# Reordering the drain of the last attention, the router products and one weight split, and adding idle products in a transformer of four layers

### What is the reference?

```python
x = x + tanh(g_xattn[0]) * lowrank_attention(layernorm(x), ctx)            # layer 0
x = x + tanh(g_ffn[0])   * moe_silu(layernorm(x))          # 8 experts, top 2, and 2 shared
x = x + tanh(g_xattn[1]) * attention_16_heads(layernorm(x), ctx, mask)     # layer 1
x = x + tanh(g_ffn[1])   * moe_of_specialists(layernorm(x))
x = x + tanh(g_xattn[2]) * (layernorm(x) @ W1 + mean(ctx) @ W2 + b)        # layer 2
x = x + tanh(g_ffn[2])   * fp4_gated_mlp(layernorm(x))
x = x + tanh(g_xattn[3]) * attention_16_heads(layernorm(x), ctx, mask)     # layer 3
x = x + tanh(g_ffn[3])   * moe_relu(layernorm(x))          # 8 experts, top 2

# moe_of_specialists: router logits = ln(x) @ router_w (128 x 8), softmax, top 2
h1 = gelu(nx @ up_W[e] + up_b[e])                          # 128 -> 512
e in (0, 4): h2 = gelu(ln(h1 @ spec0_W + spec0_b))         # 512 -> 512
e in (1, 5): h2 = ln(gelu(h1 @ spec1a_W + ..) @ spec1b_W + ..)
e in (2, 6): h2 = gelu(h1 @ spec2_W + ..)
e in (3, 7): h2 = h1
y += gate[e] * (h2 @ down_W[e] + down_b[e])                # 512 -> 128
```

### What was edited?

Five edits. (1) In the drain of layer 3's attention, VectorE computes the variances of the first half in iteration 32, behind the last group's difference, and no longer in iteration 31 ahead of it; ScalarE normalises that half in iteration 33, behind the copies that fall due in iterations 32 and 33, and no longer in iteration 31. (2) The 8-column router products of layers 1 and 3 are issued by halves of the tokens, with other products between the halves. (3) For experts 3 and 7 of layer 1, the first weight strip of the next expert is split ahead of the expert's second half (and so ahead of a weighted sum on GpSimd); expert 7 has no next expert. (4) Eight idle 512-column products are issued into the ring bank ahead of the wait of the second half's turn of expert 0 in layer 1. (5) A variable m replaces the constant 1, with the same value in every case.

```diff
--- before.py
+++ after.py
@@ -100,7 +100,7 @@
     route = lambda layer: [dict(kind="route", k=k) for k in range(26)
                            if not (layer == 0 and k >= 22 or layer == 3 and k in (2, 3))]
     second = [dict(kind="second")]
-    scores = [dict(kind="scores")]
+    scores = [dict(kind="scores", h=h) for h in range(2)]
 
     def dealt(items, more, per):
 
@@ -174,7 +174,7 @@
     down = lambda e, h: down_of(1, e, h, h + 2)
     o = order[1]
     u, s = up(0, 0), group("spec0", 1, 0, 0, TH)
-    o += u[0:3] + chain("late_scale") + u[3:4] + chain("late_stats", "late_norm") + s[0:2] + second + s[2:3] + scores
+    o += u[0:3] + chain("late_scale") + u[3:4] + chain("late_stats", "late_norm") + s[0:1] + scores[:1] + s[1:2] + second + s[2:3] + scores[1:]
     wq = [dict(kind="quantise", layer=1, i=i, k=k) for i in range(7) for k in range(9)]
     for e in range(E):
         spec = lambda kind, h, n, **m: group(kind, 1, e, h, n, **m)
@@ -195,9 +195,10 @@
             o += k[0:1]
             u, k = dealt(weave(spec("spec0", 1, TH), spec("turn", 0, 4, buf=2, hi="act"), new[4:]), k[1:], 2)
             o += u
-            u, k = dealt(nxt[:1] + weave(spec("turn", 1, 4, buf=3, hi="act"), down(e, 0), nxt[1:2]), k, 1)
+            m = 1 if e == 0 else 1
+            u, k = dealt(nxt[:m] + weave(spec("turn", 1, 4, buf=3, hi="act"), down(e, 0), nxt[m:m + 1]), k, 1)
             o += u + k
-            o += weave(nxt[2:], down(e, 1))
+            o += weave(nxt[m + 1:], down(e, 1))
         elif e % 4 == 1:
             o += weave(spec("spec1a", 0, 2, buf=2, hi="act"), up(e, 1), new[:3])
             o += weave(spec("spec1b", 0, TH), spec("spec1a", 1, 2, buf=3, hi="act"), new[3:])
@@ -209,7 +210,7 @@
             o += weave(spec("spec2", 1, 4, buf=3, hi="act"), down(e, 0), new[2:])
             o += weave(nxt, down(e, 1))
         else:
-            o += weave(up(e, 1), new)
+            o += new[:1] + weave(up(e, 1), new[1:])
             o += down(e, 0)
             o += weave(nxt, down(e, 1))
 
@@ -240,7 +241,7 @@
     turned = [piece("wgt", 3, 0, k, 0) for k in range(2)] + [piece("spread", 3, *x[n], 0) for n in range(2)]
     u, v, w, d = up3(0), up3(1), up3(2), down3(0)
     o += chain("o_turn", "o_copy") + u[0:1] + chain("o_up", "o_sum") + u[1:3] + chain("o_scale") + u[3:4] + chain("z_copy", "z_low")
-    o += v[0:3] + r[0:1] + v[3:4] + w[0:1] + chain("z_turn") + d[0:2] + scores + w[1:2] + r[1:2] + w[2:4] + d[2:4]
+    o += v[0:3] + r[0:1] + v[3:4] + w[0:1] + chain("z_turn") + d[0:2] + scores[:1] + w[1:3] + scores[1:] + r[1:2] + w[3:4] + d[2:4]
 
     u, v = up3(3), down3(1)
     a, r = dealt(weave(u, v), r[2:], 2)
@@ -929,7 +930,7 @@
                         s.activation(group(PB, g), group(SUB, g), ACT.Exp, scale=scale).then_inc(exp_done, 1)
                     if first and i == 26:
                         heads_turned(0)
-                    if first and i == 31:
+                    if first and i == B * NG + 1:
                         scaled(8, 0, X, XN)
                     if first and i == B * NG + 5:
                         turned(7, split=True, halves=(0,), bank=PS[5])
@@ -1351,7 +1352,7 @@
                     projection_added(0)
                 elif i == 30:
                     moments(0, X)
-                elif i == 31:
+                elif i == 32:
                     variances(8, 0)
                 elif i == B * NG + 8:
                     low_of_xt(2, (0,))
@@ -1675,12 +1676,13 @@
             def normed(n, buf):
                 return lambda i: buf[:, i, :], lambda i: pe.wait_ge(xn_ready, TH * NORM_STEP[n, i // TH] + i % TH + 1)
 
-            def logits(n, w, k, bank=PS[4]):
-                for t in range(B):
+            def logits(n, w, k, bank=PS[4], halves=range(2)):
+                for t in [TH * h + t for h in halves for t in range(TH)]:
                     if t % TH == 0:
                         pe.wait_ge(xt_ready, 2 * k + t // TH + 1)
                     last = mm(bank[:, t * E:(t + 1) * E], XT[:, t * S:(t + 1) * S], w)
-                last.then_inc(logit_full, 1)
+                if 1 in halves:
+                    last.then_inc(logit_full, 1)
 
             def mixture(n, layer, first_xtl):
                 start = ORDER[layer][0]["job"]
@@ -1725,10 +1727,10 @@
                         continue
                     if kind == "scores":
                         if layer == 1:
-                            logits(n, RW1[:, :], 3)
+                            logits(n, RW1[:, :], 3, halves=(s["h"],))
                         else:
                             pe.wait_ge(xth_ready, first_xtl + 2)
-                            logits(n, RW3[:, :], 7, PS[5])
+                            logits(n, RW3[:, :], 7, PS[5], (s["h"],))
                         continue
                     e, h, i, j, u = s["e"], s["h"], s["i"], s["job"], s["unit"]
                     x = (XTh[:, h * HALF:(h + 1) * HALF], XTl[:, h * HALF:(h + 1) * HALF])
@@ -1807,6 +1809,8 @@
                     elif kind == "turn":
                         if i == 0:
 
+                            if e == 0 and h == 1:
+                                keep_clock(8, ring(j))
                             pe.wait_ge(dve_freed, max(m["dve"] for m in ORDER[1] if m["kind"] in ("spec0", "spec1b")
                                                       and m["e"] == e and m["h"] == h))
                         o = ring(j)
```

### Where does the old version spend its time?

One profiled execution on the slowest core, in us unless ns is written; L12 is line 12 of the kernel. 1 busy time (PEld: TensorE's weight loads), 2 busy tenths in 40 slices (PEclk: granted clock), 3 DMA queues, 4 the chain that ended last, 5 costly groups with the idle time before them and its releaser, 6 DMA issues.

```text
span 694.2 us, 10228 instructions
## 1 busy us (share of the span) xinstructions
PE 645.5 (93%) x3585; PEld 469.7 (68%) x3599; DVE 463.7 (67%) x1082; ACT 440.9 (64%) x826; POOL 181.4 (26%) x217
## 2 busy tenths in 40 slices
PE   5889999999998999998999999998889998989997
PEld 2679996566666766776677667865556665757775
DVE  3586675687658376378667685376976763767775
ACT  5576454977567748676458486555346855978773
POOL 3433000631232141232431512032013500004521
PEclk9999999999999999999999999999999999999999
DMA  5220002030002010202020020010000300000001
GB/s 143 55 74 23 1 1 77 1 93 1 1 15 76 4 43 0 77 1 91 17 76 1 28 64 2 0 49 0 2 1 1 112 13 0 1 1 30 1 1 30
DMA packets 27361, 20.98 MB, mean 30 GB/s; under 512 B 5409, under 2 KB 22571, under 8 KB 27311
## 3 DMA queue, kind: packets, MB, share of 16 engines
q1 hardware_dynamic: 26591, 20.29, 9.6%
q10 hardware_dynamic: 720, 0.04, 0.1%
HBM read 19.80 MB, written 0.52 MB: 29 GB/s over the span
## 4 chain that ended last, share of the span: by engine, by line
PE 65%; ACT 14%; DVE 14%; issue 4%; POOL 2%; DMA 1%; SPq 0%; DVEq 0%; POOLq 0%; ACTq 0%
PE PS L1637 56%; ACT PS L905 4%; PE PS L1905 3%; ACT H1h L903 2%; ACT H2h L903 2%; PE PS L1762 2%; ACT XN L807 2%; DVE H2l L1282 2%; DVE H1l L1282 1%; PE PS L1927 1%; POOL RSTD L687 1%; ACT ATT L791 1%; PE PS L1815 1%; PE PS L1658 1%; ACT WH L791 1%
## 5 line engine op out<-in xcount | busy, mean ns | idle before, releaser
L1282 DVE TENSOR_TENSOR H2l<-PS,H2h 128x512 fp32r<-128x512 f32 x104 | 70.8, 689 | 70.3 <-ACT PS L905 69.1
L695 POOL TENSOR_TENSOR WL<-RAW,WH 128x512 fp32r<-128x512 f32 (+2 forms) x76 | 86.1, 1149 | 107.6 <-ACT WH L791 107.4
L1282 DVE TENSOR_TENSOR H1l<-PS,H1h 128x512 fp32r<-128x512 f32 x80 | 54.3, 689 | 29.9 <-ACT PS L905 29.1
L713 POOL TENSOR_TENSOR XT<-XT,YW 128x512 f32<-128x512 f32 x24 | 31.0, 1292 | 142.0 <-DVE YW L1219 141.8
L687 POOL TENSOR_TENSOR RSTD<-VE,MHALF 128x4 f32<-128x4 f32 x18 | 19.5, 1086 | 173.4 <-DVE VE L1109 137.7
L791 ACT ACTIVATE ATT<-PS 77x512 f32<-77x512 f32 (+6 forms) x92 | 46.8, 532 | 27.3 <-PE PS L1905 11.5
L1637 PE MATMUL PS<-H1h,WH 128*128 128x512 f32 x146 | 60.7, 416 | 2.3 <-DVE H1l L1282 2.3
L1637 PE MATMUL PS<-MB,identb 128*128 128x512 bf16 (+1 forms) x228 | 57.3, 372 | 2.0 <-DVE H1l L1282 0.8
L1637 PE MATMUL PS<-H1l,WH 128*128 128x512 f32 x146 | 57.5, 394 | 0.0
L1637 PE MATMUL PS<-H1h,WL 128*128 128x512 f32 x146 | 57.3, 393 | 0.0
L1637 PE MATMUL PS<-XTh,WH 128*128 128x512 f32 x128 | 52.9, 413 | 2.8 <-POOL WL L695 2.0
(11 more groups left out here) (267 smaller groups left out, 1593.0 us busy)
## 6 DMA issues: line engine op xcount, KB each, us to landing
RAW<-in_L_ffn_spec_W SPq DMA_DIRECT2D x4, 1024.0 KB, 5.5
RAW<-in_L_ffn_w SPq DMA_DIRECT2D x16, 256.0 KB, 3.0
RAW<-in_L_ffn_up_W SPq DMA_DIRECT2D x8, 256.0 KB, 2.6
RAW<-in_L_ffn_down_W SPq DMA_DIRECT2D x8, 256.0 KB, 3.2
RAW<-in_L_ffn_spec1a_W SPq DMA_DIRECT2D x2, 512.0 KB, 4.1
RAW<-in_L_ffn_spec1b_W SPq DMA_DIRECT2D x2, 512.0 KB, 5.7
RAW<-in_L_ffn_wg SPq DMA_DIRECT2D x4, 176.0 KB, 2.8
RAW<-in_L_ffn_wu SPq DMA_DIRECT2D x4, 176.0 KB, 3.0
```

The source lines that it names most:

```text
L695: g.tensor_tensor(lo, RAW[0:r["rows"], r["raw"] + s["c0"]:r["raw"] + s["c1"]], hi.bitcast(fp32), ALU.subtract).then_inc(lo_done, 1)
L713: g.tensor_tensor(y, y, YW[:, (d % 2) * HALF:(d % 2 + 1) * HALF], ALU.add).then_inc(y_added, 1)
L1282: v.tensor_tensor(lo, full, hi.bitcast(fp32), ALU.subtract).then_inc(split_done, 1)
```

### How long did it take before?

| what | value |
|---|---|
| time, median of 3 runs (lowest to highest) | 693.09 us (692.53 to 696.05) |
| the profiled execution, its own time | 695.96 us |
| its span | 694.2 us |
| TensorE matmul busy | 645.5 us (93%) |
| VectorE busy | 463.7 us (67%) |
| ScalarE busy | 440.9 us (64%) |
| GpSimd busy | 181.4 us (26%) |
| granted TensorE clock, mean of the core | 0.984 |
| chain that ended last | PE 65%, ACT 14%, DVE 14%, issue 4%, POOL 2% |

### What did the forecast say?

TensorE, busy for 93% of the span, sets the time; its few waits and low-clock stretches can be won. Terms of 3.3 + 3.3 + 1.7 + 0.9 + 0.3 = 9.5 us, 8.5 us kept, give 684.6 us, range 680.5 to 689.0.

### What happened to the run time?

Change in run time: -1.2%.

The changed kernel takes 686.61 us (median of 4 runs, 686.27 to 687.12). The kernel before, timed beside it, takes 694.32 us (692.53 to 696.05). The ratio is 0.9882, with a 95% interval of 0.9858 to 0.9907, so the change saves 7.7 us between the medians, and 6.5 to 9.9 us by the interval. The prediction counted from 693.09 us, the median of the three runs of the kernel before that were on record then.

The account below looks back on a forecast made before the run.

Parts of the forecast that it names:

- normalisation behind the copies, in the drain of the last attention: Layer 3's drain: with copies first, the 1.89 us wait and part of the low clock behind it go, 3.3 us.
- variances behind the last difference: Same drain: the last exponential comes about 0.5 us earlier, counted within the drain's 3.3 us.
- weight strip split ahead of the sum: Layer 1: TensorE's 2.0 us wait for GpSimd and 1.7 us of low clock go, less some ScalarE delay: 3.3 us.
- eight idle products ahead of the second turn: Layer 1, expert 0: the 2.50 us wait stays, but the clock (0.54 over 3.7 us) should hold, 1.7 us won.
- router products by halves, layer 1: Layer 1: the half moved ahead of the second norm's transposes fills a short wait, 0.3 us.
- router products by halves, layer 3: Layer 3: splitting may or may not prevent a clock of 0.53 for 3.5 us, worth 1.6 us; counted as 0.9 us.
- The 1.0 us held back: Whole kernel: TensorE may meet its producers a little earlier elsewhere, so 8.5 us of the 9.5 us sum was kept.

### Why was the prediction right, and where its terms were off?

The change made the kernel 7.7 us faster between the medians (694.32 to 686.61 us, ratio 0.9882). The prediction was 684.6 us with a range of 680.5 to 689.0 us: the 693.09 us of the first three runs, less 8.5 us of a sum of 9.5 us. The measured time lies in the range, and the saving is 0.8 us less than forecast; the rest of the 2.0 us between 684.6 and 686.61 us is the base, which came out at 694.32 us. Each part was also read from the two profiles as the time between the same two instructions:

| part of the change | forecast | measured |
|---|---|---|
| normalisation behind the copies, in the drain of the last attention | 3.3 us | 3.6 us |
| variances behind the last difference | part of the above | 0 |
| weight strip split ahead of the sum | 3.3 us | 2.6 us |
| eight idle products ahead of the second turn | 1.7 us | 1.4 us |
| router products by halves, layer 1 | 0.3 us | 0.6 us |
| router products by halves, layer 3 | 0.9 us | -0.15 us |
| sum | 9.5 us | 8.1 us |

That the total came so close is partly luck. Three terms were too large (strip by 0.7, idle products by 0.3, layer 3's router by 1.05 us) and two too small (drain and layer 1's router, by 0.3 us each). The 1.0 us held back was for TensorE meeting its producers earlier; this did happen, behind the strip and behind layer 3's router products, but it had no place in the sum.

**The main cause is ScalarE's order in the drain.** ScalarE works through its list in order. It waited 0.47 us for GpSimd and then normalised the first half for 1.65 us, ahead of a copy that the last group's transposes needed, and TensorE stood idle for 1.89 us. With the normalisation moved behind the copies and nothing else changed, the drain became 3.6 us shorter (14.33 to 10.70 us), and the kernel took 689.84 us against 695.36 us. Of these 5.5 us between medians the edit explains the 3.6 us; in the two profiles, which differ by 6.8 us, 3.0 us more is low clock in code that the edit doesn't touch, there in one execution and not in the other. The normalised half wasn't missed, as forecast, but by little: in that kernel it was ready at 571.96 us and its transposes started at 572.11 us (568.76 and 569.38 us in the changed kernel). With eight idle products in the wait and all orders left alone, the drain became 1.6 us shorter. So the gain is 2.0 us of wait and 1.6 us of clock, for behind the wait TensorE had a granted clock of 0.66 over 5 us.

**VectorE's half of that move did nothing.** The prediction let the last exponential come 0.5 us earlier, with the variances behind the last difference, and put the last transposes at 572.4 us on the time line of before. They came 1.56 us behind the transposes of the group before, which on that time line start at 571.43 us, so at 573.0 us. With ScalarE's move alone the distance is 1.55 us and the gain the same. Once the copy is early, TensorE's own products ahead of the transposes set their start, and half a microsecond on the exponential lies off the path.

**The strip gave 2.6 us of the 3.7 us that wait and clock seemed worth.** The prediction took off 0.4 us for ScalarE's earlier copy. In truth TensorE, running earlier and at full clock, met VectorE's low parts 8 to 10 us further on and waited for 0.35 and 0.28 us where it had not waited before. With the strip split earlier and nothing else changed it is the same 2.6 us, with waits of 0.37 and 0.28 us; 0.4 to 0.5 us of what is missing can't be assigned. With the wait only filled by idle products, 1.5 us were won and no new wait came. So here the clock is the larger part: 1.5 us, and 1.1 us for a wait of 2.0 us taken away.

**The idle products gave 1.4 us through the clock.** The wait for VectorE stayed, 0.76 us of it unfilled; the eight transposes behind it took 1.09 us instead of 1.95 us. From the transposes ahead of the wait to VectorE's first weighted output it is 20.73 us, and was 22.14 us. A kernel without the idle products, in one profile in which the clock happened to stay up behind the same wait of 2.51 us, also had 20.72 us there. So I read the gain as an insurance: 1.4 us in the executions in which the clock would fall, and nothing in the others. Of the seven profiles without the idle products, the clock fell behind this wait in six. The idle products weren't run alone.

**The step that failed is the router's in layer 3.** The prediction read a granted clock of 0.53 over 3.5 us as a loss of 1.6 us that the split may win back. The low clock did go, and nothing was won, because other engines pace that stretch (in the kernel before, VectorE is busy for 3.40 and ScalarE for 3.50 of its 3.50 us, and VectorE has the router's arithmetic between the low parts): with the half-speed stretch two products about 15 us later didn't wait, and with full speed they waited 1.02 and 0.21 us for VectorE's low parts. With the split alone the kernel took 695.24 us against 695.24 us (ratio 0.9985 to 1.0021), and it lengthened the way to a common point by 0.13 us. With the drain's two moves alone the low clock was away too, the router products unsplit, the waits of 1.11 us and 0.20 us were there as well, and the way to the common point was 18.43 us against 18.45 us with the low clock.

The Trainium skill, on the page "TensorE: Matmul & The Clock Gate", in the section "Terms", puts the penalty of a throttled stretch at its time x (1 - K/N), which is half of it at half clock. An estimate by that rule, with the mean granted clock of each stretch for K/N, puts the one in the drain at 1.7 us (5.0 x 0.34), and 1.6 us came back when it was prevented; the strip's at 1.7 us (4.8 x 0.36), and 1.5 us came back; but the one behind the router products at 1.6 us (3.5 x 0.47), and nothing came back. So the rule held here where TensorE was the limit, and where it wasn't, it gave a ceiling.

**Layer 1's router products** were worth 0.6 us. The half moved ahead gives ScalarE time, so that the four transposes of the second norm take 0.60 us and no longer 1.18 us. Before, ScalarE normalised the second half until 185.27 us, 0.8 us into the transposes; after, it was done at 183.79 us, just ahead of them. This is read from the two profiles, before and after, and no run has it alone:

```profile
184.47 1.18 PE L1658 MATMUL PS<-ident,XM 128*128 128x128 f32 x4
```

```profile
183.85 0.60 PE L1659 MATMUL PS<-ident,XM 128*128 128x128 f32 x4
```

**Not of the change.** The two profiled spans differ by 9.4 us, 1.3 us more than the parts explain. About 0.6 us of it arose within the first 19 us, and 0.9 us near 30 us, both in code that the change doesn't touch. At the second place, the profile before had a granted clock of 0.57 over 4.0 us, and the one after had 1.00.

What stays open is whether splitting the router products has any bearing on the clock: the low clock behind them was absent in both profiles with the split, but also in two of the six without it, and the four others had it.

### What carries over to other kernels?

When an in-order engine has work at hand that is not yet due and a copy that another engine waits for, put the copy first, and look at what the delayed result really meets. A wait of about 2 us in front of TensorE was worth up to twice its length here because of the low clock behind it, and idle products win the clock's part where the wait itself can't be removed (1.4 to 1.6 us at three places). Measure such an edit between the same two instructions in both profiles: with ScalarE's order alone changed, the medians differed by 5.5 us where the edit was worth 3.6 us. And before a low-clock stretch is put into a sum, look 10 to 20 us behind it for the engine that paces TensorE: if VectorE or ScalarE has next to no idle time there, the loss is already hidden.

### What did the runs show of the hardware?

The low clock behind a wait isn't the same in every execution. Behind the 2.5 us wait in layer 1 it was there in the profile of the kernel before (granted clock 0.54) and absent in one of a kernel with the same code there and a wait of 2.51 us. Behind the 1.89 us wait in the drain it was 0.66 over 5.0 us in one profile and 0.55 over 6.9 us in another, whose drain took 1.1 us longer. The three that could be told apart (drain, strip, expert 0's second turn) moved the end by 1.4 to 1.6 us each where TensorE was the limit. A further stretch, near 470 us, was at 0.59 over 4.2 us before and at 1.00 in three other profiles, and these gained 1.6 us there, in code that no edit touches.

I read such stretches as the larger part of why the times of the kernel before spread. In its 42 runs the mean granted clock goes with the time: the 13 runs at 0.988 or more took 691.4 to 693.4 us, the 29 runs at 0.987 or less 693.8 to 696.8 us. The four runs of the kernel after had 0.993 to 0.996 and took 686.3 to 687.1 us. The mean alone doesn't order the runs of every kernel, though: with the strip's wait filled, four runs at 0.991 took 693.1 to 694.3 us and four at 0.986 took 692.4 to 696.2 us. That fits a low clock which costs 1.4 to 1.6 us in one place and nothing in another. Why a stretch comes in one execution and not in the next, no run here shows.
